# ACT scales a drive ahead of its evacuations, expert outputs are summed on TensorE, and the norms' small operations run on Pool

**Trace summary.** One profiled execution on the slowest core, in us unless ns is written; L12 is line 12 of the kernel. 1 busy time (PEld: TensorE's weight loads), 2 busy tenths in 40 slices (PEclk: granted clock), 3 DMA queues, 4 the chain that ended last, 5 costly groups with the idle time before them and its releaser, 6 DMA issues. The chain is left out here.

```text
span 2680.2 us, 41415 instructions
## 1 busy us (share of the span) xinstructions
PE 2154.3 (80%) x12842; PEld 1617.8 (60%) x12842; DVE 2106.9 (79%) x2869; ACT 1920.1 (72%) x3510; POOL 1930.9 (72%) x1134
## 2 busy tenths in 40 slices
PE   4777667888888888887888788887888888877994
PEld 2555455666666666665665666665666666666773
DVE  3899997679778887798778988789977898789222
ACT  4878665877877777877687787777887787776442
POOL 2989779766878668776788758886597877887222
PEclk8888777888988889898898899988898898988997
DMA  4444335655565655655556655665556565565683
GB/s 143 150 149 162 117 127 179 192 186 183 179 203 177 196 165 182 198 197 161 186 186 191 191 182 178 201 206 168 178 186 200 173 214 175 191 197 174 180 245 94
DMA packets 325644, 478.42 MB, mean 178 GB/s; under 512 B 32024, under 2 KB 207408, under 8 KB 325424
## 3 DMA queue, kind: packets, MB, share of 16 engines
q1 hardware_dynamic: 317232, 458.97, 53.7%
q0 software_dynamic: 8192, 16.79, 2.0%
HBM read 445.82 MB, written 29.83 MB: 177 GB/s over the span
## 5 line engine op out<-in xcount | busy, mean ns | idle before, releaser
L1054 POOL TENSOR_TENSOR state<-state,rows_bc 128x1024 f32<-128x1024 f32 x512 | 1207.6, 2360 | 361.9 <-DVE last L1221 221.1
L641 PE MATMUL y_acc<-ident,state 128*128 128x128 f32 x4096 | 603.7, 296 | 113.3 <-POOL state L1054 113.2
L641 PEld LDWEIGHTS y_acc<-ident,state 128*128 128x128 f32 x4096 | 523.6, 155 | 144.8 <-POOL state L1054 136.3
L1213 DVE TENSOR_TENSOR_SCAN state<-decay,last,drive 128x512 f32<-128x512 f32 x400 | 497.5, 1272 | 59.6 <-DVE drive L1190 31.7
L1213 DVE TENSOR_TENSOR_SCAN state<-decay,drive 128x512 f32<-128x512 f32 x400 | 474.5, 1213 | 43.7 <-ACT decay L822 33.1
L774 PE MATMUL scratch<-xsT,w 128*128 128x128 f32 x2704 | 441.0, 312 | 0.0
L774 PEld LDWEIGHTS scratch<-xsT,w 128*128 128x128 f32 x2704 | 370.7, 213 | 92.3 <-issue 92.3
L1043 POOL TENSOR_TENSOR drive<-dtu,rows_bc 128x512 f32<-128x512 f32 x288 | 367.4, 1276 | 81.9 <-DMA rows_bc<-bc_rows 61.3
L810 ACT ACTIVATE decay<-dt,a_neg 128x512 f32<-128x512 f32 x512 | 364.8, 714 | 8.6 <-POOL dt L1061 7.1
L1190 DVE TENSOR_TENSOR drive<-dtu,rows_bc 128x512 f32<-128x512 f32 x512 | 348.6, 681 | 3.6 <-DMA rows_bc<-bc_rows 0.6
L955 ACT ACTIVATE g_act<-scratch 128x512 f32<-128x512 f32 x184 | 109.8, 597 | 247.9 <-PE scratch L774 239.7
(11 more groups left out here) (148 smaller groups left out, 3130.7 us busy)
## 6 DMA issues: line engine op xcount, KB each, us to landing
rows_bc<-bc_rows SPq DMA_DIRECT2D x512, 512.0 KB, 4.4
w<-in_W SPq DMA_DIRECT2D x522, 256.0 KB
xs<-x_sorted SPq DMA_DIRECT2D x184, 64.0 KB, 3.6
y_sorted<-ys SPq DMA_DIRECT2D x88, 128.0 KB
rows_bc<-in_W SPq DMA_DIRECT2D x30, 256.0 KB
xn<-in_x SPq DMA_DIRECT2D x8, 512.0 KB, 5.9
res<-in_x SPq DMA_DIRECT2D x8, 512.0 KB, 7.8
out<-x SPq DMA_DIRECT2D x8, 512.0 KB, 5.4
```

The source lines that it names most:

```text
L641: mm = pe.matmul(y_acc[:, i, h * P:(h + 1) * P], state[:, k % 4, h, i * P:(i + 1) * P], ident[:], start=False, stop=(n == N - 1), is_trans ...
L1054: pool.tensor_tensor(state[:, k % 4], state[:, k % 4], rows_bc[:, row(q, k), 1:2, :].to_broadcast([P, NH, CH]), ALU.mult).then_inc(product ...
L1213: dve.tensor_tensor_scan(state[:, k % 4, h, :], decay, drive, last[:, n, h:h + 1] if s % NC else 0.0, ALU.mult, ALU.add).then_inc(scan_rea ...
```

**Timings so far.**

| | value |
|---|---|
| time, median of 3 runs | 2693.05 us (2684.78 to 2696.55) |
| the profiled execution | 2682.0 us, span 2680.2 us |
| granted TensorE clock, mean | 0.886 |
| busy: PE / DVE / ACT / POOL | 80% / 79% / 72% / 72% of the span |
| the scans | first drive scaled at 67.6 us, last at 2468.5 us, 512 steps between |
| PE granted clock by fortieths of the span | 0.7 to 0.9 |

**Task.**

```python
xn = layernorm(x) * gamma + beta
def mamba(x, ...):                                  # D_INNER 256, D_STATE 16
    u, z = split(x @ in_w.T)
    u = silu(causal_conv4(u) + conv_b)
    x_dbl = u @ xproj_w.T
    dt = softplus(x_dbl[..., :8] @ dt_w.T + dt_b)
    Bm, Cm = x_dbl[..., 8:24], x_dbl[..., 24:]
    A = -exp(A_log)
    dA, dBu = exp(dt[..., None] * A), dt[..., None] * Bm[:, :, None, :] * u[..., None]
    h = dA_t * h + dBu_t;  y_t = einsum('bdn,bn->bd', h, C_t)      # scan over the tokens
    return ((y + u * D) * silu(z)) @ out_w.T
x = layernorm(x + (x + mamba_f(xn) + flip(mamba_b(flip(xn)))))
top_vals, top_idx = top_k(x @ Wg + bg, 2);  w = softmax(top_vals)
expert e: y_e = ((x @ W0[e] + b0[e]) * silu(x @ W1[e] + b1[e])) @ W2[e] + b2[e]
x = layernorm(x + sum over the two chosen experts of w * y_e(x))
```

**Change tried.** Three things. First, in the steps that make a turned drive, ACT runs its decay and its four scalings right behind the first decay of the step, ahead of the evacuations of PSUM tiles; the `drv` tile takes the first place among the tiles of its step. Second, `combine` on DVE is replaced: ACT multiplies the gathered rows in place by their weights (`weigh`, 16 operations of 128x128 for each sequence), PE sums the two experts' rows through two accumulating matmuls with the identity (`mix`, two tiles of 128x512 for each sequence), and DVE adds each tile to `x1` from PSUM with one operation (`mixed`). Third, `spread` and `newton_step` run on POOL, with one or two operations more, since the fused two-operation form is split. Besides, the steps in which the scatters, the gathers, the expert units and the tile `z` fall are moved a little: scatters and gathers mostly come in pairs on every other step.

```diff
@@ -47,22 +47,34 @@
 
 
 FINISH = {2: ("turn", 0), 3: ("turn", 1), 5: ("out", 0)}
-PREPARE = {0: ("u", 0), 1: ("u", 1), 4: ("z", 0), 5: ("z", 1), 8: ("xdbl", 0), 10: ("dt", 0), 11: ("dt", 1)}
-GATE, SESSION, ROWS_OUT, SOFT, SUM, SKIP, ODD = 1, 7, 10, 12, 13, 13, 14
+PREPARE = {0: ("u", 0), 1: ("u", 1), 3: ("z", 0), 4: ("z", 1), 8: ("xdbl", 0), 10: ("dt", 0), 11: ("dt", 1)}
+GATE, SESSION, ROWS_OUT, SOFT, SUM, SKIP, ODD = 1, 6, 10, 12, 13, 13, 14
 B_TURN, DTU_TURN = 9, 15
 NEXT_TURN = {29: 0, 30: 1, 45: 2, 46: 3}
 ROUTE = {12: ("best", 0), 13: ("comb", 0)}
 ROUTE_TILES = {10: [("x1T", 0), ("x1T", 1)], 11: [("logits", 0)], 13: [("rank", 0)]}
-COMBINE = {44 + 2 * i: i for i in range(BLK)}
+WEIGH = {46: 0, 50: 1, 54: 2, 58: 3}
+MIX = {51: 0, 58: 1}
 NORMS = {
     6: [("stats", -1, 1)], 7: [("spread", -1, "mid")], 8: [("root", -1, "mid"), ("newton", -1, "mid")], 9: [("apply", -1, 1)],
     59: [("stats", 2, 0), ("stats", -2, 2)], 60: [("spread", 0, "ends")], 61: [("root", 0, "ends")],
     62: [("newton", 0, "ends")], 63: [("apply", -2, 2)], 2: [("apply", 1, 0)],
 }
-SCATTER = {15 + i: i for i in range(2 * BLK)}
-GATHER = {41 + i: i for i in range(2 * BLK)}
+
+
+def spread_out(*slots):
+
+    table = {}
+    for j, k in enumerate(slots):
+        table.setdefault(k, []).append(j)
+    assert len(slots) == 2 * BLK
+    return table
+
+
+SCATTER = spread_out(16, 17, 18, 18, 20, 20, 22, 22, 24, 24, 26, 26, 28, 28, 30, 30)
+GATHER = spread_out(41, 42, 42, 44, 44, 46, 46, 48, 50, 50, 52, 52, 54, 54, 56, 56)
 SP_EVENTS = {1: ("store", -3), 12: ("res_load", 0), 52: ("xn_load", 2)}
-UNIT_STARTS = (37, 42, 47, 53, 58, 63, 69, 74, 79, 85, 90, 95)
+UNIT_STARTS = (36, 41, 47, 52, 57, 63, 68, 73, 79, 84, 89, 95)
 AROUND = (32,) + UNIT_STARTS + (100,)
 
 
@@ -92,8 +104,8 @@
             ffn_at(start_of(u) + j, "g", 2 * u + j, 0)
             ffn_at(start_of(u) + 3 + j, "h", 2 * u + j, 0)
 
-SCRATCH_TILES = ("u", "z", "xdbl", "dt", "turn", "out", "xnT", "x1T", "logits", "rank", "fold", "g", "h", "bT", "dT", "drv")
-BY_VECTOR = ("out", "rank", "h")
+SCRATCH_TILES = ("u", "z", "xdbl", "dt", "turn", "out", "xnT", "x1T", "logits", "rank", "fold", "g", "h", "bT", "dT", "drv", "mix")
+BY_VECTOR = ("out", "rank", "h", "mix")
 
 
 def ffn_slot(k, *names):
@@ -110,6 +122,8 @@
 
     seg, local = divmod(k, N)
     tiles = []
+    if (k + 1) % N in TURNED:
+        tiles.append(("drv", 0, k + 1, 0))
     if local in FINISH:
         name, i = FINISH[local]
         tiles.append((name, (seg - 1) // NSEG, (seg - 1) % NSEG, i))
@@ -120,12 +134,12 @@
         tiles.append(("bT", *following_of(seg), 0))
     if local == DTU_TURN:
         tiles.append(("dT", *following_of(seg), 0))
-    if (k + 1) % N in TURNED:
-        tiles.append(("drv", 0, k + 1, 0))
     if k in NEXT_TURN:
         tiles.append(("xnT", 1, 0, NEXT_TURN[k]))
     for name, i in ROUTE_TILES.get(k, []):
         tiles.append((name, -1, 0, i))
+    if k in MIX:
+        tiles.append(("mix", -2, 0, MIX[k]))
     return tiles + ffn_slot(k, "fold", "g", "h")
 
 
@@ -150,18 +164,19 @@
     if ROUTE.get(k - 1, ("",))[0] == "best":
         decays.insert(1, ("ratio", -1))
     decays[1:1] = [e for e in NORMS.get(k, []) if e[0] == "root"]
+    if (k + 2) % N in TURNED:
+        decays[1:1] = [("decay1", *at(k + 2)), ("turned_drive", *at(k + 2))]
     events += decays
-    if (k + 2) % N in TURNED:
-        events += [("decay1", *at(k + 2)), ("turned_drive", *at(k + 2))]
     events += ffn_slot(k, "silu")
     if local == SESSION:
         events.append(("zsilu", *following))
     if local == SOFT:
         events.append(("soft", *following))
+    if k in WEIGH:
+        events.append(("weigh", -2, WEIGH[k]))
     if local == SKIP:
         events.append(("du", *following))
-    if k in GATHER:
-        events.append(("gather", -2, GATHER[k]))
+    events += [("gather", -2, j) for j in GATHER.get(k, [])]
     if (k + 1) % N in PLAIN:
         events.append(("drive1", *at(k + 1)))
     events.append(("product", *at(k - 1)))
@@ -180,13 +195,10 @@
         events.append(("rows_store", *following))
     if k in ROUTE:
         events.append((ROUTE[k][0], -1, ROUTE[k][1]))
-    if k in COMBINE:
-        events.append(("combine", -2, COMBINE[k]))
     events += [e for e in NORMS.get(k, []) if e[0] != "root"]
     if k in SP_EVENTS:
         events.append(SP_EVENTS[k])
-    if k in SCATTER:
-        events.append(("scatter", -1, SCATTER[k]))
+    events += [("scatter", -1, j) for j in SCATTER.get(k, [])]
     return events + ffn_slot(k, "xs_load") + ffn_slot(k, "tile_load") + ffn_slot(k, "y_store")
 
 
...
@@ -733,6 +746,12 @@
                     for j in range(BLK):
                         mm = pe.matmul(bank[:, j * E:(j + 1) * E], x1T[:, j * P:(j + 1) * P], wg[:],
                                        start=True, stop=True)
+                elif name == "mix":
+                    pe.wait_ge(weighed, 4 * q + 2 * (i + 1))
+                    claim()
+                    for c in range(2):
+                        mm = pe.matmul(bank, ident[:], y_back[:, c * BLK + i * CB:c * BLK + (i + 1) * CB, :].rearrange(
+                            "p i d -> p (i d)"), start=(c == 0), stop=(c == 1))
                 elif name == "rank":
                     pe.wait_ge(chosen_ready, q + 1)
                     claim()
@@ -964,6 +983,15 @@
                         ins = act.activation(xsT[:, (s + 1) % 2, 0:n],
                                              bank[:, 2 * P:(2 + n) * P].rearrange("p (i t) -> p i t", i=n), ACT.Copy)
                     ins.then_inc(left, 1)
+
+            def weigh(q, part):
+
+                for i in (2 * part, 2 * part + 1):
+                    act.wait_ge(gathered[i], 16 * 2 * (q + 1))
+                    for c, w in enumerate((weight1, weight2)):
+                        ins = act.activation(y_back[:, c * BLK + i, :], y_back[:, c * BLK + i, :], ACT.Copy,
+                                             scale=w[:, q % 2, i:i + 1])
+                ins.then_inc(weighed, 1)
 
             def bias_parts():
 
...
@@ -1066,6 +1097,51 @@
                 pool.wait_ge(uc_ready, q * NSEG + s + 1)
                 wait(pool, drive1_ready, (q * NSEG + s - 1) * len(PLAIN))
                 pool.tensor_tensor(dtu1[:, s % 2, :], dt[:, s % 2, 1, :], uc[:, 1, :], ALU.mult).then_inc(dtu_ready, 1)
+
+            def live(b, group):
+
+                if group == "mid":
+                    return 0, slice(0, BLK)
+                ends = ends_of(b)
+                return 1, slice(0 if 0 in ends else BLK, 2 * BLK if 2 in ends else BLK)
+
+            def settle(ins):
+
+                steps_done[0] += 1
+                ins.then_inc(settled, 1)
+                pool.wait_ge(settled, steps_done[0])
+
+            def spread(b, group):
+
+                g, at = live(b, group)
+                if group == "mid":
+                    pool.wait_ge(stats_ready, STATS_NO[b - 1, 1] + 1)
+                    wait(pool, x1_ready, b - 1)
+                else:
+                    ends = ends_of(b)
+                    pool.wait_ge(stats_ready, STATS_NO[b + (2, 0, -2)[ends[-1]], ends[-1]] + 1)
+                    wait(pool, xn_ready, min(b + 2, B))
+                    wait(pool, rows_ready, b - 2)
+                st, v, apt = stats[g][:, at], var[g][:, at], apart[g][:, at]
+                pool.tensor_tensor(mean[g][:, at], st[:, :, 1], st[:, :, 4], ALU.add)
+                pool.tensor_tensor(apt, st[:, :, 1], st[:, :, 4], ALU.subtract)
+                settle(pool.tensor_tensor(v, st[:, :, 2], st[:, :, 5], ALU.add))
+                pool.tensor_scalar(v, v, 1.0 / D, EPS, ALU.mult, ALU.add)
+                settle(pool.tensor_tensor(apt, apt, apt, ALU.mult))
+                settle(pool.tensor_scalar(apt, apt, 0.25, None, ALU.mult))
+                pool.tensor_tensor(v, v, apt, ALU.add).then_inc(var_ready, 1)
+
+            def newton_step(b, group):
+
+                pool.wait_ge(root_ready, NORM_NO[b, group] + 1)
+                g, at = live(b, group)
+                n, r = newton[g][:, at], rstd[g][:, at]
+                settle(pool.tensor_tensor(n, var[g][:, at], r, ALU.mult))
+                settle(pool.tensor_tensor(n, n, r, ALU.mult))
+                settle(pool.tensor_scalar(n, n, -0.5, 1.5, ALU.mult, ALU.add))
+                settle(pool.tensor_tensor(r, n, r, ALU.mult))
+                settle(pool.tensor_tensor(n, mean[g][:, at], r, ALU.mult))
+                pool.tensor_scalar(shift[g][:, at], n, -0.5, None, ALU.mult).then_inc(newton_ready, 1)
 
             def scatter(q, j):
 
...
@@ -1137,49 +1217,13 @@
                 elif which == 1:
                     left_wait(dve, b, ("out", -1, NSEG - 1, 0))
                 else:
-                    dve.wait_ge(combined, q + 1)
+                    for i in range(2):
+                        bank_wait(dve, TILE_AT["mix", q, i])
                 src = (xn[:], res[:], x1[:, q % 2])[which]
```

(71 more changed lines are left out.)

**Estimate beforehand.** The prediction took VectorE to set the pace where the change acts, busy 38.95 of 40 us where expert outputs are combined. It summed 108 + 35 - 38 = 105 us less, to 2588 us, range 2520 to 2665.

**After the run.** Faster: a run takes 2.7% less time than it did.

| | before | after |
|---|---|---|
| median of 4 runs each | 2691.49 us | 2617.63 us (2614.68 to 2625.22) |
| ratio of the times | | 0.9728, 95% interval 0.9683 to 0.9772 |
| span of the profiled execution | 2680.2 us | 2616.3 us |
| mean granted TensorE clock | 0.886 | 0.899 |

A forecast was written before the change was run, and what follows sets the result against it.

The forecast's parts named there:

- VectorE held up by GpSimd: Combining on VectorE: first operation of a pair takes 1689 ns, the second 352, read as waiting during GpSimd's long multiply.
- 239 us less busy time: VectorE: loses 130.6 us of combining and 119.4 us of norm operations, gains 11 us of additions; net 239 of 2107 us.
- 45% of it, 108 us: Share of VectorE's net 239 us counted as time saved, since other engines and inputs bind outside the stretches VectorE paces.
- 38 us for the new work on the other engines: Part of the work added to ScalarE, TensorE and GpSimd that was counted on the path, against the gain.
- ScalarE's weighing: Combining on ScalarE: 128 added scalings at 0.39 us, 50 us.
- GpSimd's part: Norms on GpSimd: some 13 small operations and their semaphore round trips, 20 times, estimated at 60 to 80 us.
- TensorE's sum: Combining on TensorE: 32 added matmuls at 0.61 us, 19 us.
- The turned drive: Scaled drive ahead of ScalarE's evacuations: addresses 170.6 us of VectorE's waits; 35 us counted, since evacuations come later.
- The other side: GpSimd in ScalarE's queue, ScalarE and TensorE waiting for gathered rows: both fall behind the scan, 2720 us; chance of slower 0.07.

**Why the prediction was right in direction and size of the main part, and what it missed.**

**The main cause.** The kernel gets faster because about 220 us of work and waiting are taken off VectorE. Of the busy time of the operations removed, some two thirds were waiting for GpSimd, by an estimate from the durations of the same operations when nothing held them up (171 of 250 us). With this relief alone (norms on GpSimd, expert outputs weighed on ScalarE and summed on TensorE, nothing else changed) it took 2622.1 us, 72 us under the kernel before, ratio 0.973. The whole change took 2617.6 us, 74 under. What the rest of the change does on top of the relief cancels. One part is the order: ScalarE scales the turned drive earlier. With every operation group at its old step this brings another 46 us, to 2576.5. The other is the tables of steps, which place tile z with its SiLU, the expert units and the scatters and gathers: moved, they take 41 us back.

**VectorE held up by GpSimd.** The forecast read the 1689 ns of a 128x128 operation beside 352 ns of its twin as waiting for GpSimd's multiply. That holds: in the kernel before, 48 of the 64 operations of 128x128 began under a long GpSimd operation and took 2.13 us on average, the other 16 took 0.35; the twin, which runs right behind, never met one. A 128x8 operation that starts under one ends with it (2.22 us), and takes 0.17 us otherwise. On GpSimd the 128x8 operations have a mean of 0.20 us. It foresaw 239 us less busy time on VectorE; 224 came.

**How much of it reaches the time.** The forecast counted 45% of it, 108 us, and against it 38 us for the new work on the other engines: net 70 us. The kernel with the relief alone gained 72. Only this net was measured: neither the 45% nor the 38 us was seen by itself, so that the two came out together is partly luck. Putting the norms' operations back raised VectorE's busy time by 110 us and the time by 31; putting the combining back raised the time by 15, which is not clear of the noise. The rest of VectorE's saved time became idle time: in the changed kernel VectorE waits 226 us for the experts' tiles (118 before) and 83 us ahead of the gates (37 before).

**The costs.** ScalarE's weighing was put at 50 us and took 41.2; GpSimd's part, at 60 to 80 us, shows as 55 us of operations and a busy time 41 us higher. TensorE's sum was put at 19 us and took 36.4: a 128x512 float32 product is two instructions in the profile, 64 instead of 32, so the mean of one instruction was multiplied by the number of products. How much of this wrong term is on the path no run shows.

**The turned drive.** Forecast: 35 us, since VectorE waited 170.6 us for it. With the moved tables, putting the old order back changed nothing measurable (2619.3 against 2617.6 us), though the wait rose from 80 to 146 us; with the old tables the new order was worth 46 us and the wait fell from 225 to 74. So the size depended on a part that the forecast left out: the 35 us fit neither case, and why the order pays only with the old tables is open.

**The step that failed** is that omission. The sum had no term for the moved steps of tile z, the expert units, the scatters and gathers, which the diff shows first, and gave no reason for counting them at nothing. With all of them put back and the rest kept the kernel took 2576.5 us: they cost 41 us, more than the gap between the forecast of 105 us and the 74 measured. Without them the gain would have been 114 us. About 30 of the 41 belong to z, its SiLU and the expert units as a set; the other 11, from the paired scatters and gathers, are within the intervals. (These runs are from two chips; by the ratios to the kernel before it is 26 and 17.) Why one step earlier is worse isn't settled. The profile shows only where, and the differences are of one execution each: VectorE's wait for the states' sum ahead of the gates is 83.2 us with the moved tables and 58.6 without, while PE's wait for GpSimd's products is 187.4 against 138.6. The runs did not separate the fullness of the three PSUM banks from the order in ScalarE's queue as the cause; moving the SiLU also puts one of ScalarE's decays ahead of another in each segment.

**The other side** of the forecast, engines that wait in order for each other, is in the tail, which is what comes behind the last drive of the scans: TensorE, which now sums the gathered rows, stands idle 14.6 and 6.3 us ahead of the last two sums, and the tail grew from 208.5 to 231.8 us. With the combining put back on VectorE the tail was 217.3 us. Nothing in the tail holds VectorE up, since GpSimd has no multiplies there (the last combining operations of the kernel before take 0.35 us), so the new way has no gain to show in it. It cost some 15 us there, and the whole change was a gain all the same.

**What to carry to other kernels.**

A small operation with a mean many times that of its twin is waiting inside its busy time: look in the timelines whether it ends with an operation of another engine, and move it out of that engine's way. Operations with one input in PSUM weren't held up here; moving an input there was not tried. Cost every part of a change, the tables that place work in steps too, and where two parts share something (here a table load, or the banks), move and test them together. Of time taken off an engine at 79% expect a part, here a third, and look at the start and end of the pipeline by themselves.

**What the runs showed of the hardware that was not expected.**

- A 128x8 operation costs GpSimd about what it costs VectorE (0.20 us against 0.17 when nothing holds it up), while at 128x512 it is 1.28 against 0.68 us: these short operations lost little on GpSimd.
- VectorE's operations of 128x512 with one input in PSUM were not slowed by GpSimd at all (in the kernel before, the 315 drives that began under a long GpSimd operation have a mean of 681 ns, as the others), while a 128x8 or 128x16 operation with both inputs in SBUF took up to 2.35 us.
- A VectorE operation held up by one GpSimd operation can also wait for the next, though that one begins later: 18 of 64 operations of 128x128 took 2.98 to 3.50 us in this way, and 0.35 us when nothing ran.
- Two SiLUs one step apart instead of in the same step brought 50 more table loads of 1283 ns, 64 us of ScalarE. The two kernels with them, which also differ from the changed kernel in where z or the units run, were 34 and 78 us slower than it.
